# A transformer block with routed experts: the order of the first loads, who loads late weights, and who sums the last rows

### Which function is being tuned?

```python
mod = (silu(c) @ wmod).reshape(8, 6, 1, -1)
sa, ca, ga, sb, cb, gb = (mod[:, i] for i in range(6))
ga, gb = (sign(g) * maximum(abs(g), 0.25) for g in (ga, gb))
h = layernorm(x) * (1 + ca) + sa
x = x + ga * attention(h)          # 8 heads, 2 of K and V, RoPE, normed q, k, v, window 64, softcap
h = layernorm(x) * (1 + cb) + sb
x = x + gb * (routed(h) + shared(h))   # 4 of 16 experts for each token, and 2 shared ones
```

### Which lines change?

Loads: only the first 512 columns of `wmod` are loaded ahead of the first product, the others later; `ident` and `wqkv` are loaded by ScalarE's queue; `x` comes in five transfers instead of four; the first two raw weights come behind these. VectorE makes the statistics of sequence 0 before it reads the first product's result, and those of the sequences 2 to 7 in two steps instead of one in each. GpSimd's memset of `probs` moves a step back. Raw weights that wait for a place are loaded by ScalarE within the units. At the end, tiles 8 to 15 stay in PSUM behind their last shared unit, and TensorE adds the four routed rows by four products with the identity; tiles 0 to 7 are summed by GpSimd as before. Loads and stores follow the order in which the tiles are combined.

```diff
-STAGED = {9: 17, 10: 16, 11: 15, 12: 14, 15: 17}
+STAGED = {9: 17, 10: 16, 11: 15, 12: 14, 15: 17, 16: -2, 17: -1}
+LOAD_AT = {HIGH_AT[BEFORE[n]] + 3: n for n in range(EARLY, NE) if BEFORE[n] in HIGH_AT}
...
+        LOADS = [range(0, 1), range(1, 2), range(2, 4), range(4, 6), range(6, 8)]
+        STATS = {-1: range(2, 5), 0: range(5, 8)}
...
-            sp.dma_start(wmod, a["wmod"]).then_inc(s.wmod_in, 16)
+            sp.dma_start(wmod[:, :, 0:2 * HID], a["wmod"][:, :, 0:2 * HID]).then_inc(s.wmod_in, 16)
+            load_x(0)
...
-            load_x(0)
-            load_raw(sp, a, w, 0)
-            load_raw(sp, a, w, 1)
-            sp.dma_start(ident[:], a["ident"]).then_inc(s.w_in, 16)
-            sp.dma_start(wqkv[:], a["wqkv"]).then_inc(s.w_in, 16)
             sp.dma_start(rope[:], a["rope"]).then_inc(s.w_in, 16)
+            load_x(1)
+            sp.dma_start(wmod[:, :, 2 * HID:6 * HID], a["wmod"][:, :, 2 * HID:6 * HID]).then_inc(s.wmod_rows_in, 16)
...
+            load_x(2)
+            load_raw(sp, a, w, 0)
+            load_raw(sp, a, w, 1)
...
-                if b + 3 < B:
-                    first_rstd(b + 3)
-                if b == -2:
+                if b in STATS:
+                    first_rstd(STATS[b])
+                if b == -1:
                     pool.wait_ge(s.cols_mm, 1)
                     pool.wait_ge(s.rows_mm, 1)
                     pool.memset(probs[:, :, :, SC:PC], MASKED_P).then_inc(s.probs_set, 1)
...
+            act.dma_start(ident[:], a["ident"]).then_inc(s.id_in, 16)
+            act.dma_start(wqkv[:], a["wqkv"]).then_inc(s.wq_in, 16)
...
                 if b == -2:
                     layernorm1_stats(0)
                     layernorm1_apply(0)
+                    columns()
...
-    results = [sc_ps[:, 3], qkv_ps[:, 1]]
+    results = [sc_ps[:, 3], qkv_ps[:, 1], pv[:]]
...
+    COMBINE_AT = SHARED * FIRST + TILES + 6
+    PUT = {}
+    for t in range(FIRST, NT):
+        PUT.setdefault(last[TILES + t] + 5, []).append(t)
+    for t in range(FIRST):
+        PUT.setdefault(COMBINE_AT + t, []).append(t)
+    ORDER = [t for u in sorted(PUT) for t in PUT[u]]
...
-        for n in range(EARLY + 2, 16):
-            load_raw(sp, a, w, n)
+        for n in range(EARLY + 2, NE):
+            if n not in LOAD_AT.values():
+                load_raw(sp, a, w, n)
...
-            if i in (10, 11):
-                load_raw(sp, a, w, 6 + i)
...
-        for t in range(NT):
+        for t in ORDER:
             rows = y_d[t * P * TOPK:(t + 1) * P * TOPK].rearrange("(p k) h -> p (k h)", k=TOPK)
             sp.dma_start(yt[:, t], rows).then_inc(yt_in[t], 16)
-            if t % 4 == 0:
-                sp.dma_start(x1t[:, t:t + 4], x1d[t:t + 4].rearrange("t p h -> p t h")).then_inc(x1_in[t // 4], 16)
+            sp.dma_start(x1t[:, t], x1d[t]).then_inc(yt_in[t], 16)
...
-        for t in range(NT):
-            pool.wait_ge(yt_in[t], 16)
+        for t in range(FIRST):
+            pool.wait_ge(yt_in[t], 32)
...
+            if u in LOAD_AT:
+                load_raw(act, a, w, LOAD_AT[u])
...
+        else:
+            dve.wait_ge(s.total, t - FIRST + 1)
+            dve.wait_ge(gb_in, 16 * B)
+            dve.tensor_tensor(yt[:, t, HID:2 * HID], results[y_bank(TILES + t)][:, 0:HID], gb[:, t // QT], ALU.mult).then_inc(s.taken, 1)
+            dve.wait_ge(s.taken, t - FIRST + 1)
         dve.tensor_tensor(x1t[:, t], yt[:, t, HID:2 * HID], x1t[:, t], ALU.add).then_inc(s.stored, 1)
...
+        def add_rows(t):
+
+            pe.wait_ge(yt_in[t], 32)
+            o = results[y_bank(TILES + t)][:, 0:HID]
+            for k in range(TOPK):
+                mm = pe.matmul(o, ident[:], yt[:, t, k * HID:(k + 1) * HID], start=False, stop=(k == TOPK - 1))
+            mm.then_inc(s.total, 1)
...
             if 0 <= u - 3 < N:
                 down_mm(u - 3)
+            if ends(u - 5) and units[u - 5][0] >= FIRST + TILES:
+                add_rows(units[u - 5][0] - TILES)
```

More of the change, by code:

```diff
@@ L182, in build @@
         stage = {n: nc.alloc_sbuf_tensor_at(f"w_stage{n}", [P, RAW], F32, offset=address(nc, low) + 4 * (n - SHARED) * WE)
-                 for n in sorted(set(STAGED.values()))}
+                 for n in sorted(set(STAGED.values())) if n > 0}
         routed = nc.alloc_sbuf_tensor_at("w_routed", [P, E, WE], F32R, offset=address(nc, low))
@@ L212, in split_done, with load_raw @@
     eng.wait_ge(w.low_b, n + 1)
-def load_raw(sp, a, w, n):
+def load_raw(eng, a, w, n):
     if BEFORE[n] is not None:
-        split_done(sp, w, BEFORE[n])
-    sp.dma_start(unsplit(w, n), a["w_raw"][n]).then_inc(w.raw_in[PLACE_OF[n]], 16)
+        split_done(eng, w, BEFORE[n])
+    eng.dma_start(unsplit(w, n), a["w_raw"][n]).then_inc(w.raw_in[PLACE_OF[n]], 16)
 def split_high(act, w, n):
@@ L276, in attention @@
         stats = sb("stats", [P, QT, 6])
-        mv = sb("mv", [P, QT, 2])
-        veps = sb("veps", [P, QT])
+        mv = sb("mv", [P, NT, 2])
+        veps = sb("veps", [P, NT])
         veps2 = sb("veps2", [P, QT])
         meansq = sb("meansq", [P, QT * NG])
-        rstd = sb("rstd", [P, QT])
+        rstd = sb("rstd", [P, NT])
         xhat = sb("xhat", [P, QT, HID])
@@ L334, in attention @@
         s = named({n: sem(n) for n in (
-            "c_in w_in wmod_in wo_in ct_tanh_done ct_silu_done cols_mm rows_mm cols_done rows_copied rows_neg_done "
-            "rows_sign_done rows_sign2 rows_done rows_stored x1_stored zeros_set heads_zeroed consts_set pool_consts probs_set wqkvh_done wqkvl_done woh_done wol_done "
+            "c_in id_in wq_in w_in wmod_in wmod_rows_in wo_in ct_tanh_done ct_silu_done cols_mm rows_mm cols_done rows_copied rows_gates "
+            "rows_done rows_stored written zeros_set pool_consts probs_set wqkvh_done wqkvl_done woh_done wol_done "
             "stats_done mv_done var_eps rstd_done xhat_done xhat_t ht_done hth_done htl_done qkv_mm qkv_done rcos_done rsin_done "
@@ L340, in attention @@
             "stats2_done mv2_done var2_eps rstd2_done xhat2_done scaled2_done h2_done h2_t h2t_done logits_mm gate_done").split()})
-        x_in = [sem(f"x_in{b}") for b in range(B // 2)]
+        LOADS = [range(0, 1), range(1, 2), range(2, 4), range(4, 6), range(6, 8)]
+        x_in = [sem(f"x_in{j}") for j in range(len(LOADS))]
         mod_in = [sem(f"mod_in{p}") for p in range(2)]
+        STATS = {-1: range(2, 5), 0: range(5, 8)}
         f = experts(nc, a, out, mod_rows, x1d, rows_d, y_d, hrow, ident, tab, w, r, g, sc_ps, qkv_ps, tp, pv, sem, s)
@@ L357, in _, with load_x @@
         def _(sp):
+            def load_x(j):
+                b = LOADS[j]
+                src = a["x"][b.start:b.stop].rearrange("b (t p) h -> p (b t) h", p=P)
+                sp.dma_start(x1[:, b.start * QT:b.stop * QT], src).then_inc(x_in[j], 16)
             sp.dma_start(ct[:], a["ct"]).then_inc(s.c_in, 16)
-            sp.dma_start(wmod, a["wmod"]).then_inc(s.wmod_in, 16)
-            def load_x(b):
-                src = a["x"][2 * b:2 * b + 2].rearrange("b (t p) h -> p (b t) h", p=P)
-                sp.dma_start(x1[:, 2 * b * QT:(2 * b + 2) * QT], src).then_inc(x_in[b], 16)
+            sp.dma_start(wmod[:, :, 0:2 * HID], a["wmod"][:, :, 0:2 * HID]).then_inc(s.wmod_in, 16)
+            load_x(0)
             def load_mod(b, p):
@@ L382, in _ @@
             sp.dma_start(before_f[:], a["before"]).then_inc(r.small_in, 16)
-            for b in range(1, B // 2):
-                load_x(b)
+            for j in range(3, len(LOADS)):
+                load_x(j)
             sp.wait_ge(s.rows_done, 2)
@@ L391, in store_x1 @@
                 sp.wait_ge(s.x1_done, b + 1)
-                sp.dma_start(x1d[b * QT:(b + 1) * QT].rearrange("t p h -> p t h"), x1[:, b * QT:(b + 1) * QT]).then_inc(s.x1_stored, 16)
+                sp.dma_start(x1d[b * QT:(b + 1) * QT].rearrange("t p h -> p t h"), x1[:, b * QT:(b + 1) * QT]).then_inc(s.written, 16)
             load_raw(sp, a, w, 2)
@@ L404, in _ @@
             for e in range(E):
-                sp.dma_start(rows_d[e * CAP:e * CAP + P], zeros[:]).then_inc(s.heads_zeroed, 16)
+                sp.dma_start(rows_d[e * CAP:e * CAP + P], zeros[:]).then_inc(s.written, 16)
             store_x1(B - 2)
             store_x1(B - 1)
-            sp.wait_ge(s.x1_stored, 16 * B)
-            sp.wait_ge(s.heads_zeroed, 16 * E)
+            sp.wait_ge(s.written, 16 * (B + E))
             sp.wait_ge(s.gate_done, B)
@@ L421, in first_rstd @@
             def first_rstd(b):
-                pool.wait_ge(s.var_eps, b + 1)
-                pool.tensor_tensor(rstd[:], veps[:], minus_half[:, 0:QT], ALU.pow).then_inc(s.rstd_done, 1)
+                part = slice(b.start * QT, b.stop * QT)
+                pool.wait_ge(s.var_eps, b.stop)
+                pool.tensor_tensor(rstd[:, part], veps[:, part], minus_half[:, 0:len(b) * QT], ALU.pow).then_inc(s.rstd_done, len(b))
             def rotate_sin(b):
@@ L453, in step @@
                     pool.wait_ge(s.pool_consts, 3)
```

(129 more changed lines are left out.)

### Where does the old version spend its time?

How to read it: one execution, slowest core, us unless ns; L and a number is a source line. 1 busy time by engine, 2 the same in 40 slices (tenths; PEclk the granted TensorE clock), 3 DMA queues, 4 the chain that set the end, 5 groups by cost and what they waited for, 6 DMA issues and landing times.

```text
span 527.2 us, 10596 instructions
## 1 busy us (share of the span) xinstructions
PE 419.9 (80%) x2841; PEld 381.2 (72%) x2841; DVE 384.8 (73%) x1179; ACT 244.1 (46%) x569; POOL 255.7 (48%) x266
## 2 busy tenths in 40 slices
PE   2636986979886877877775959999999999998553
PEld 2334975858675756676775859999999999988442
DVE  1359588798778585568694857877777777747997
ACT  1355482652635140422343746666666666654210
POOL 0052643606394938737370034554444445446990
PEclk9975697968697765588797998999999999999876
DMA  8405024030331212823646143444444444529932
GB/s 309 150 0 159 14 83 143 4 98 0 96 95 47 93 49 82 316 76 111 234 158 189 35 147 124 144 137 144 140 138 144 137 149 136 161 90 353 396 119 90
DMA packets 38294, 69.68 MB, mean 132 GB/s; under 512 B 5720, under 2 KB 27864, under 8 KB 38112
## 3 DMA queue, kind: packets, MB, share of 16 engines
q1 hardware_dynamic: 31328, 49.08, 29.5%
q0 software_dynamic: 6912, 19.93, 10.2%
HBM read 42.49 MB, written 26.51 MB: 131 GB/s over the span
## 4 chain that ended last, share of the span: by engine, by line
PE 53%; DVE 24%; issue 8%; ACT 5%; POOL 4%; DMA 3%; DVEq 0%; SPq 0%; ACTq 0%; POOLq 0%
PE sc_ps L1630 6%; PE sc_ps L1632 5%; PE sc_ps L1631 5%; PE qkv_ps L1613 4%; DVE yt L1476 2%; POOL rows_d L1282 2%; DVE yt L1479 2%; PE qkv_ps L904 2%; PE sc_ps L965 2%; PE pv L1062 2%; PE pv L995 1%; PE pv L996 1%; PE sc_ps L1652 1%; PE pv L993 1%; DVE f_htl L1567 1%
## 5 line engine op out<-in xcount | busy, mean ns | idle before, releaser
L1414 POOL DMA_INDIRECT y_d<-yout,to x80 | 80.9, 1012 | 113.3 <-ACT yout L1448 108.6
L1282 POOL DMA_INDIRECT rows_d<-hrow,slots x64 | 66.8, 1044 | 41.2 <-issue 16.4
L441 POOL TENSOR_TENSOR rn<-meansq,minus_half 128x12 f32<-128x12 f32 x16 | 36.7, 2307 | 64.9 <-DVE meansq L703 64.9
L1427 ACT ACTIVATE f_xh<-qkv_ps 128x256 fp32r<-128x256 f32 x96 | 36.9, 384 | 62.2 <-PE qkv_ps L1613 62.2
L1560 DVE SCALAR_TENSOR_TENSOR hid<-silu,xin,sc_ps 128x64 f32<-128x64 f32 (+1 forms) x160 | 47.2, 335 | 22.1 <-ACT silu L1432 17.5
L1630 PE MATMUL sc_ps<-w_routed,f_xh 128*128 x160 | 59.0, 369 | 0.0
L1432 ACT ACTIVATE silu<-sc_ps 128x176 f32<-128x176 f32 x112 | 35.6, 318 | 47.5 <-PE sc_ps L1632 47.4
L1538 DVE TENSOR_TENSOR f_xl<-qkv_ps,f_xh 128x256 fp32r<-128x256 f32 x96 | 40.6, 423 | 22.3 <-ACT f_xh L1427 18.1
L1632 PE MATMUL sc_ps<-w_routed,f_xh 128*128 x160 | 52.2, 326 | 0.0
L1631 PE MATMUL sc_ps<-w_routed,f_xl 128*128 x160 | 52.1, 326 | 0.0
L1613 PE MATMUL qkv_ps<-ident,xin 128*128 128x128 f32 x160 | 31.6, 280 | 10.5 <-DMA xin<-rows_d 10.5
(11 more groups left out here) (261 smaller groups left out, 1367.3 us busy)
## 6 DMA issues: line engine op xcount, KB each, us to landing
xin<-rows_d SPq DMA_DIRECT2D x80, 144.0 KB, 2.2
yt<-y_d SPq DMA_DIRECT2D x16, 512.0 KB, 11.6
raw<-in_w_raw SPq DMA_DIRECT2D x13, 608.0 KB, 4.9
mod<-mod_rows SPq DMA_DIRECT2D x8, 384.0 KB, 4.0
w_stage<-in_w_raw SPq DMA_DIRECT2D x5, 608.0 KB, 5.0
rows_d<-zeros SPq DMA_DIRECT2D x16, 144.0 KB, 3.4
x<-in_x SPq DMA_DIRECT2D x4, 512.0 KB, 8.2
x1d<-x SPq DMA_DIRECT2D x8, 256.0 KB, 4.7
```

Of the source, the lines that this page charges most:

```text
L441: pool.tensor_tensor(rn[:, part], meansq[:, part], minus_half[:, part], ALU.pow).then_inc(s.rn_done, 1)
L1282: pool.indirect_dma_start(rows_d, bass.IndirectOffsetOnAxis(ap=r.slots[:, t, k:k + 1], axis=0), hrow[:, t], None).then_inc(r.sent[t // QT] ...
L1414: pool.indirect_dma_start(y_d, bass.IndirectOffsetOnAxis(ap=to[:, i:i + 1], axis=0), yout[:, i % YR], None)\
L1427: act.activation(xh[:, j % XB], xt_ps[:], ACT.Copy).then_inc(s.xh, 1)
```

### How long did it take before?

| what | before |
|---|---|
| median of three runs | 530.24 us |
| the profiled execution | 529.46 us, its span 527.2 us |
| PE busy, whole span | 419.9 us (80%) |
| DVE, POOL, ACT busy | 384.8, 255.7, 244.1 us |
| PE busy, 330 to 470 us | 138.55 of 140 us |
| 482 to 513 us: PE, DVE, POOL busy | 17.39, 30.52, 29.91 of 31 us |
| 482 to 513 us: DMA | 77% busy, 291 GB/s |

### Did it help?

New time over old: 0.9537, so faster.

| | before | after |
|---|---|---|
| median of 10 runs each | 529.95 us (522.98 to 533.5) | 512.81 us (501.51 to 514.46) |
| ratio of the fastest runs | | 0.9537, 95% interval 0.9447 to 0.9626 |
| span of the profiled run | 527.2 us | 501.2 us |

The kernel became faster. The ratio uses only the runs within 1.5% of the fastest of each kernel, which leaves out nine of the changed kernel's fourteen runs on record.

The account below looks back on a forecast made before the run. The prediction took the chain of waits to bound the kernel, with VectorE still the limit of the last stage. From 530.2 us it subtracted 8, 4 and 10 us to reach 508 us, range 499 to 518 us.

Parts of the forecast that it names:

- the start: Front: first product and layernorm statistics some 4 us earlier, GpSimd's rotation freed of the memset 4 us more; 8 us together.
- the middle: Routed units: the 3.83 us wait for an expert's rows goes once ScalarE, not SyncE, reloads raw weights; 4 us less.
- the end: Last stage: less slowing by GpSimd and fewer VectorE operations; VectorE still the limit, TensorE's products in idle time; 10 us earlier.
- The other half of that term: Last stage: GpSimd sums half the tiles, so about 18 us less slowing of VectorE's additions, within the 10 us.
- The way in which it could have failed: TensorE waits for each tile's rows, so transfers pace the end and first loads only change places; about 529 us; 0.05 within 1%.

### Why the prediction came out right in all, and where it was wrong

The prediction was 508 us (499 to 518 us), as 8 us at the start, 4 us in the middle and 10 us at the end. The median came to 512.81 us. That the total lies in the range is partly luck: the end gave 8 to 9 us less than its term, the middle some 2 to 5 us more, and only the start came as its term said.

**The main causes.** Two parts made nearly all of the gain. ScalarE's loading of late weights, alone in the kernel before, brought a ratio of 0.9783 (0.9696 to 0.987) and a routed stage of 183.8 us instead of 191.7 us; the ratio stands for some 11 us, of which these 7.9 us are the change's and about 4 us lie, in the profiled run, in the attention, which it leaves alone. The new front alone brought 0.9818 (0.9773 to 0.9862) and first score products at 38.58 us instead of 45.84 us. The new last stage alone brought 0.9986 (0.9934 to 1.0037). The front, the routed stage and the last stage of the changed kernel are 7.6, 6.4 and 2.3 us shorter; they add to 16.3 us, and the medians lie 17.1 us apart.

**The start: right.** The prediction had 4 us from earlier products and statistics and 4 us from the memset that moves away. The first product starts only 1.3 us earlier (6.50 instead of 7.84 us), but the statistics no longer stand behind its result, so the first projection starts at 14.05 instead of 18.55 us. GpSimd's rotation (RoPE), freed of the memset, starts at 19.25 instead of 27.38 us: 4.5 us as the projection, and 3.6 us more. The first scores are 7.6 us earlier, and with the new front alone the kernel kept that: its medians lie 8.6 us apart.

**The middle: the mechanism right, the term too small.** The prediction took 3.83 us, the time of the late rows from their issue to landing. PE's own idle time was 5.02 us, since the rows were also issued late, and behind it PE ran 5.3 us at the granted clock of 0.50 before it was back at 1.00: about 7.4 us in all, by the steps of its units. The routed stage of the changed kernel was 6.4 us shorter in the profiled run, and 8.6 and 8.9 us in two other runs that are alike up to there. The term should have been read from PE, the engine that waits, and with the slower units behind the wait. The cause itself, that SyncE stood before a reload, was shown in two runs: with two weights exchanged so that the first reload waits for an earlier split, but still on SyncE, the routed stage took 187.7 us; with the loads on ScalarE, 183.8 us.

**The end: the step that failed.** The prediction left VectorE the limit of the last stage, ended it 10 us earlier by VectorE's savings, and put TensorE's products at nothing: "TensorE's 32 added products fit in its idle time". That was wrong, and with it the 10 us. VectorE did save 13.3 us of busy time (46.89 to 33.60 us), but the stage became 2.3 us shorter (1.5 us with this part alone), or 1.2 and 0.6 us when it is counted from the issue of the last store to `y_d`. PE has idle time there, but not at the place where the products stand: behind a tile's last unit and ahead of the next one's work. A tile's four products took 1.73 us in the chain at full clock, as eight records of 0.216 us each (one tile's took twice that, at the lower clock), and VectorE waited 9.8 us for them. With one product instead of four for each tile the stage took 46.1 us instead of 50.7 us, and all of the 4.6 us lay behind GpSimd's last addition. The Trainium skill, FP8 and Floating Point Precision, TensorE Precision Notes, gives four passes for true FP32; one product of 256 columns takes 0.43 us here, at 2.4 GHz about four cycles a column, which agrees.

The other half of that term was also less than forecast: GpSimd's eight tiles still slow VectorE and delay it. Without GpSimd's sums the stage took 42.4 us instead of 50.7 us, and VectorE's two-input additions 0.42 us instead of up to 1.47 us. So both engines that share the summing hold the stage: GpSimd's additions until 477 us, through VectorE, and PE's products after that. The two gains lie in different stretches: the 4.6 us behind 477 us, and about 8.1 of the 8.3 us ahead of the fourth tile's products, at 480 us. The two runs were not combined, so what both would give is open; whether VectorE's wait for the sums or its slowing counts for more is open too.

**The way in which it could have failed** was that PE waits for each tile's rows to be loaded. It waited 0.9 us for loads in the whole last stage; that did not happen.

**The profiles and the clock.** The profiled runs differ by 26.0 us, of which 9.7 us lie in the attention and routing. That is not the change: the changed kernel, the one without GpSimd's sums and the one with a single product for each tile are alike up to there, and took 226.95, 236.07 and 238.84 us for this stretch, at granted clocks of 0.83, 0.77 and 0.75. The kernel before took 236.66 us at 0.77, so at the same clock the two are alike here. The mean clock does not give the length alone: with the new front alone the stretch took 234.22 us at 0.75. What decides the clock of a run was not tried; of the changed kernel's fourteen runs the three shortest, 501.5 to 503.2 us, had mean clocks of 0.897 to 0.901, the others 0.853 to 0.883. So the ratio of 0.9537 owes a part to runs at a better clock, and about 16 us is what the stages show for the change.

### What carries over to other kernels?

Cost a wait on the engine that stands still, with the slower clock behind it, and not by the latency of the transfer that ended it. A queue that issues prefetches should not also carry loads that wait for another engine: one such wait holds back every prefetch behind it. Work moved to an engine with idle time is free only if that time lies where the work must stand in its order; and before two runs are subtracted, compare stretches in which both kernels do the same.

### What was not expected of the hardware?

- Beside a running GpSimd addition, VectorE's multiplication with one input in PSUM took 0.42 us (two cases), and its operations with two inputs in SBUF up to 1.47 us, mostly 0.83 us and more; alone, these took 0.42 us too. The Trainium skill, SBUF — State Buffer, Who interferes with whom, says just this of two SBUF inputs and a GpSimd operation that reads SBUF; the trace agrees.
- The attention and routing stage took 227 to 239 us in three runs of the same code, 12 us apart, at granted clocks of 0.83 to 0.75; PE was busy for 177.7 to 195.5 us with the same 1305 products, and VectorE for 178.4 to 179.0 us in all three.
- GpSimd's power for three sequences together (128x6) took 3.30 us the first time and 1.32 us the second, and 0.72 us for one sequence (128x2). In the first, it stood on the chain; what slowed it was not tried.
